# Two convolution layers on eight cores: a fourth partition block of the band buffer carries one more tap in late strips

## What was changed

In strips 42 to 59 SyncE issues four more copies. They fill the fourth block of 32 partitions of `band` with the rows one down and two columns on, which is the window of tap 5 (row offset 1, column offset 2). The matmuls with column offset 0 then read 128 partitions instead of 96, with tap 5's diagonal in the fourth block. VectorE's list of a strip loses tap 5 and has nine instructions in a new order. The fourth block of the diagonals is made once at the start.

```diff
--- before.py
+++ after.py
@@ -45,10 +45,15 @@
 PE_COLUMNS = 2
 
 TAIL = N - 4
+
+
+FOURTH = N - CONV_LEAD - 3
+FOURTH_TAP = 5
 A_TAPS = tuple(3 * dy + dx for dx in range(PE_COLUMNS, 3) for dy in range(3))
 SEED_TAP = 0
 ADDED_TAP = 8
 ORDER = "BBBBBABABA"
+FOURTH_ORDER = "BBBBABBBA"
 
 
 def vector_ops(n):
@@ -57,8 +62,9 @@
         return [(1, tap, 4 * q, 4) for tap in range(SEED_TAP + 1, ADDED_TAP) for q in range(2)]
     if n >= TAIL:
         return [(1, tap, 0, PS) for tap in range(SEED_TAP + 1, ADDED_TAP)]
-    taps = {"A": iter(A_TAPS), "B": iter(range(SEED_TAP + 1, ADDED_TAP))}
-    return [(int(which == "B"), next(taps[which]), 0, PS) for which in ORDER]
+    fourth = n >= FOURTH
+    taps = {"A": iter([tap for tap in A_TAPS if not fourth or tap != FOURTH_TAP]), "B": iter(range(SEED_TAP + 1, ADDED_TAP))}
+    return [(int(which == "B"), next(taps[which]), 0, PS) for which in (FOURTH_ORDER if fourth else ORDER)]
 
 
 def count_ops():
@@ -69,6 +75,15 @@
 
 
 OPS_BEFORE = count_ops()
+
+
+def fourth_copy(n):
+    return FOURTH <= n < TAIL
+
+
+def band_copies(n):
+
+    return sum(16 if fourth_copy(m) else 12 for m in range(n % BAND_RING, n + 1, BAND_RING))
 
 
 def taps_done(n, c):
@@ -285,6 +300,13 @@
                     sp.dma_start(band[QUAD * dy:QUAD * dy + QUAD, n % BAND_RING, g],
                                  plane[QUAD * g:QUAD * g + QUAD, 0, top:top + PS, :]).then_inc(band_in[n % BAND_RING], 16)
 
+            def copy_fourth(n):
+                top = PS * (n % RING) + 1
+                for g in range(4):
+                    sp.dma_start(band[3 * QUAD:4 * QUAD, n % BAND_RING, g].rearrange("p r w -> p (r w)")[:, 0:PS * (W + 2) - 2],
+                                 plane[QUAD * g:QUAD * g + QUAD, 0, top:top + PS, :].rearrange("p r w -> p (r w)")[:, 2:PS * (W + 2)]
+                                 ).then_inc(band_in[n % BAND_RING], 16)
+
             def upper_rows(n):
                 sp.wait_ge(kept, 4 * n + 3)
                 sp.wait_ge(top_padded, n // RING + 1)
@@ -292,6 +314,8 @@
                     sp.wait_ge(started, n - BAND_RING + 1)
                 copy_rows(n, 0)
                 copy_rows(n, 1)
+                if fourth_copy(n):
+                    copy_fourth(n)
 
             def lower_rows(n):
                 strip_ready(sp, n, 0)
@@ -308,7 +332,7 @@
             sp.dma_start(sq[:, :, :], square).then_inc(first_weights, 16)
             sp.dma_start(w0_sb, w0).then_inc(first_weights, 16)
             for dst, src in ((pick_sb, pick), (fft_sb, fft), (w_out_sb[:, :], w_out), (w_in_sb[:, :], w_in),
-                             (w_dw_sb[:, :, :], w_dw.rearrange("(c p) t -> p c t", p=HID)), (w_band_sb[0:3 * QUAD, :], w_band)):
+                             (w_dw_sb[:, :, :], w_dw.rearrange("(c p) t -> p c t", p=HID)), (w_band_sb[:, :], w_band)):
                 sp.dma_start(dst, src).then_inc(weights_in, 16)
             for g in range(STRIPS // 2, X_RING):
                 load(g)
@@ -676,11 +700,12 @@
 
             def pe_taps(n, q, rows, columns):
 
-                pe.wait_ge(band_in[n % BAND_RING], 192 * (n // BAND_RING + 1))
+                pe.wait_ge(band_in[n % BAND_RING], 16 * band_copies(n))
                 for dx in range(columns):
+                    deep = 4 * QUAD if dx == 0 and fourth_copy(n) else 3 * QUAD
                     for g in range(4):
-                        last = nc.tensor.matmul(rows[QUAD * g:QUAD * g + QUAD], diagonals[0:3 * QUAD, 4 * dx + g, :],
-                                                band[0:3 * QUAD, n % BAND_RING, g, 4 * q:4 * q + 4, dx:dx + W],
+                        last = nc.tensor.matmul(rows[QUAD * g:QUAD * g + QUAD], diagonals[0:deep, 4 * dx + g, :],
+                                                band[0:deep, n % BAND_RING, g, 4 * q:4 * q + 4, dx:dx + W],
                                                 start=(dx == 0), stop=(dx == columns - 1))
                 return last
 
@@ -785,13 +810,13 @@
             nc.vector.memset(plane[:, :, :, W + 1:W + 2], 0.0).then_inc(vector_cleared, 1)
             dve.wait_ge(first_weights, 16 * 2)
             dve.wait_ge(weights_in, 16 * WEIGHT_LOADS)
-            for dy in range(3):
+            for dy in range(4):
                 last = nc.vector.tensor_copy(blocks[QUAD * dy:QUAD * dy + QUAD, :],
                                              ident[QUAD * dy:QUAD * dy + QUAD, QUAD * dy:QUAD * dy + QUAD])
             last.then_inc(vector_cleared, 1)
             dve.wait_ge(vector_cleared, 3)
-            nc.vector.tensor_tensor(diagonals[0:3 * QUAD], blocks[0:3 * QUAD].unsqueeze(1).broadcast_to([3 * QUAD, 12, QUAD]),
-                                    w_band_sb[0:3 * QUAD].unsqueeze(2).broadcast_to([3 * QUAD, 12, QUAD]),
+            nc.vector.tensor_tensor(diagonals[:, :, :], blocks[:, :].unsqueeze(1).broadcast_to([4 * QUAD, 12, QUAD]),
+                                    w_band_sb[:, :].unsqueeze(2).broadcast_to([4 * QUAD, 12, QUAD]),
                                     ALU.mult).then_inc(diagonals_done, 1)
             dve.wait_ge(side_full, USES[-1, "G"])
             nc.vector.tensor_copy(gains[:, :], side[:, 0:2 * HID]).then_inc(side_free, 1)
@@ -956,7 +981,8 @@
         "w0": w0,
         "w_in": np.concatenate([a["L1_conv_w_in"].T] * 2, 0),
         "w_dw": a["L1_conv_w_dw"].reshape(2 * HID, TAPS),
-        "w_band": taps.transpose(2, 1, 3, 0).reshape(TAPS // 3 * QUAD, 12),
+        "w_band": np.concatenate([taps.transpose(2, 1, 3, 0).reshape(TAPS // 3 * QUAD, 12),
+                                  np.concatenate([taps[:, :, FOURTH_TAP // 3, FOURTH_TAP % 3].T] * 3, 1)], 0),
         "fft": a["L1_conv_fft_params"].reshape(2 * HID, 5 * PS).T,
         "w_out": a["L1_conv_w_out"].T,
     }
```

## The program it belongs to

```python
def reference(x, L0_w, w_in, w_dw, fft_params, w_out):      # x: 32 x 64 x 128 x 128, f32
    x = x + conv3x3(binarize(group_norm(x)), binarize(L0_w))
    v = group_norm(x)                                       # 32 groups of 2 channels
    h = einsum('oc,bchw->bohw', w_in, v)                    # 64 -> 256 channels
    h = irfft2(rfft2(patches_8x8(h)) * fft_params)          # each 8 x 8 patch on its own
    h = depthwise_conv3x3(h, w_dw)                          # 9 taps for each channel
    x1, x2 = split(h, 2, axis=1)                            # two halves of 128 channels
    return x + einsum('oc,bchw->bohw', w_out, gelu(x1) * x2)
```

## Baseline

| | |
|---|---|
| time, median of 3 | 987.66 us (986.98 to 1039.88) |
| time of the profiled execution | 987.73 us |
| its span on the slowest core | 985.9 us (cores: 981.0 to 985.9) |
| mean granted clock of the cores | 0.986 to 0.991 |
| TensorE matmul busy | 919.1 us (93%) |
| VectorE busy | 842.7 us (85%), 753 instructions |
| ScalarE busy | 695.4 us (71%) |
| GpSimd busy | 723.3 us (73%) |
| copies into `band` | 768 of 130 KB, median 2.5 us from issue to landing |

### Profiler output for the unedited kernel

One profiled execution on the slowest core, in us unless ns is written; L12 is line 12 of the kernel. 1 busy time (PEld: TensorE's weight loads), 2 busy tenths in 40 slices (PEclk: granted clock), 3 DMA queues, 4 the chain that ended last, 5 costly groups with the idle time before them and its releaser, 6 DMA issues.

```text
span 985.9 us, 18673 instructions; the slowest of 8 cores (981.0 to 985.9 us)
## 1 busy us (share of the span) xinstructions
PE 919.1 (93%) x6814; PEld 530.0 (54%) x6814; DVE 842.7 (85%) x753; ACT 695.4 (71%) x1018; POOL 723.3 (73%) x379
## 2 busy tenths in 40 slices
PE   0889999999999999999999999999999999999975
PEld 0246555555556555655555565556555555566521
DVE  0563999989889998998889999999999999999866
ACT  3735877877687778777767777777677777777632
POOL 0002688878888898888789888988788888888752
PEclk9999999999999999999999999999999999999977
DMA  9908667877677888576667665575566666665651
GB/s 195 220 3 187 139 154 171 187 163 164 154 165 163 175 188 176 129 166 147 138 140 172 150 148 133 124 159 134 118 144 153 152 141 148 140 151 133 141 136 33
DMA packets 123550, 146.24 MB, mean 148 GB/s; under 512 B 16500, under 2 KB 98628, under 8 KB 123460
## 3 DMA queue, kind: packets, MB, share of 16 engines
q1 hardware_dynamic: 123460, 145.04, 66.2%
HBM read 25.96 MB, written 16.78 MB: 43 GB/s over the span
## 4 chain that ended last, share of the span: by engine, by line
POOL 64%; issue 21%; PE 9%; SPq 2%; DVE 1%; ACT 1%; DMA 1%; POOLq 0%; ACTq 0%; DVEq 0%
POOL filtered L369 22%; POOL second L376 14%; POOL gate L382 14%; POOL X L386 8%; POOL X L390 6%; PE sums L682 2%; PE fresh L673 2%; SPq L304 2%; PE sums L635 1%; PE sums L631 1%; PE mixed_h L664 1%; DVE sums L851 1%; DMA w_band_sb<-in_w_band 1%; PE side L651 0%; PE side L707 0%
## 5 line engine op out<-in xcount | busy, mean ns | idle before, releaser
L851 DVE SCALAR_TENSOR_TENSOR sums<-plane,w_dw_sb,sums 128x1024 f32<-128x1024 f32 (+1 forms) x510 | 632.0, 1273 | 85.1 <-ACT sums L511 76.7
L673 PEld LDWEIGHTS fresh<-sq,filtered 128*128 128x128 f32 x2048 | 247.8, 191 | 99.8 <-issue 93.8
L673 PE MATMUL fresh<-sq,filtered 128*128 128x128 f32 x2048 | 294.6, 287 | 4.6 <-ACT plane L489 3.8
L369 POOL TENSOR_TENSOR filtered<-copied_h,gains 128x1024 f32<-128x1024 f32 x122 | 289.7, 2374 | 4.2 <-PE fresh L673 2.5
L682 PE MATMUL sums<-band,diagonals 96*32 96x512 f32 x2064 | 241.0, 609 | 11.8 <-DVE gate L851 5.6
L489 ACT COPY plane<-fresh 128x512 f32<-128x512 f32 x256 | 151.1, 590 | 61.1 <-PE fresh L673 51.8
L386 POOL TENSOR_TENSOR X<-projected,X 128x512 f32<-128x512 f32 x63 | 81.0, 1286 | 147.2 <-ACT projected L538 147.2
L382 POOL TENSOR_TENSOR gate<-second,gate 128x1024 f32<-128x1024 f32 x63 | 148.8, 2361 | 10.0 <-ACT gate L526 0.8
L376 POOL TENSOR_TENSOR second<-product,second 128x1024 f32<-128x1024 f32 x63 | 150.6, 2391 | 0.9 <-ACT product L516 0.9
L664 PE MATMUL mixed_h<-w_in_sb,spectra 64*128 64x256 f32 x1024 | 145.2, 402 | 1.0 <-DVE filtered L826 1.0
L478 ACT COPY copied_h<-mixed_h 128x1024 f32<-128x1024 f32 x122 | 122.8, 1006 | 32.8 <-PE mixed_h L664 32.8
(11 more groups left out here) (82 smaller groups left out, 709.7 us busy)
## 6 DMA issues: line engine op xcount, KB each, us to landing
band<-plane SPq DMA_DIRECT2D x768, 130.0 KB, 2.5
X<-in_x SPq DMA_DIRECT2D x64, 256.0 KB, 5.8
result<-X SPq DMA_DIRECT2D x126, 128.0 KB, 2.5
stat_x<-in_x SPq DMA_DIRECT2D x32, 256.0 KB, 6.7
filtered<-in_w SPq DMA_DIRECT2D x1, 288.0 KB, 7.2
sq<-in_square SPq DMA_DIRECT2D x1, 256.0 KB, 7.0
result<-X SPq DMA_DIRECT2D x4, 64.0 KB, 2.1
w_in_sb<-in_w_in SPq DMA_DIRECT2D x1, 128.0 KB
```

The lines of the kernel that those rows point to most:

```text
L369: nc.gpsimd.tensor_tensor(filtered[:, u % UNITS, :, :], copied_h[:, u % 2, :, :], gains[:, :].unsqueeze(1).broadcast_to([128, 4, 2 * HID]) ...
L673: last = nc.tensor.matmul(fresh[:, r, :], filtered[:, u % UNITS, 2 * (r % 2) + r // 2, HID * c:HID * c + HID], to_pixels, start=True, stop ...
L851: nc.vector.scalar_tensor_tensor(out=goes, in0=window(n, c, tap, row, rows), scalar=w_dw_sb[:, c, tap:tap + 1], in1=there, op0=ALU.mult, o ...
```

## Measured

Change in run time: -0.68%.

The changed kernel takes 981.37 us where the kernel before takes 987.57 us (medians of six runs each). The ratio of the times is 0.9932, with a 95% interval of 0.9916 to 0.9948: faster by 0.7%, and by less than 2%. So the medians are 6.2 us apart, but the gain by the ratio is 6.7 us of 987.57. The profiled executions have spans of 979.4 and 985.9 us.

What follows compares the result with a forecast made beforehand. The prediction took VectorE's 12.8 us a strip as the bound, passing to TensorE at 12.62 us. Only TensorE's wait, 0.32 us in each of 18 strips, about 5.8 us, comes off 987.57 us: 982.0 us predicted, range 977 to 988 us.

Steps and rivals of the forecast that it cites:

- VectorE needs 12.8 us of a strip: In strips 42 to 59 before the change, ten vector taps of about 1.28 us were said to fill VectorE for 12.8 us.
- The limit passes to TensorE at 12.62 us: In strips 42 to 59, with VectorE down to about 11.5 us, TensorE's own 12.62 us a strip was to set the pace.
- 0.32 us a strip, 5.8 us in all: Gain in strips 42 to 59: only TensorE's wait goes, 4.5 us in 14 strips, 0.32 each, times 18 about 5.8 us.
- Nothing more is gained in the last four strips: The four strips behind strips 42 to 59 were to stay as before, with no further gain.
- The deeper matmuls are free: In strips 42 to 59 eight of a strip's sixteen matmuls deepen from 96 to 128 partitions; TensorE gets no more matmuls.
- The copies are hidden: On SyncE's queue, 16 copies and two stores take some 11.2 of 12.62 us; lower rows still land ahead of the band taps.
- the strongest way to a slower kernel: Fuller queue and engines stretch issue and landing by 3.5 us beyond 2.7 us slack; TensorE waits 0.8 us in 18 strips, about 1002 us.

## Review

### Why the prediction was right, and which of its steps were off

The main cause of the result is the vector tap taken away in each of the 18 late strips, because TensorE no longer waits for VectorE's last tap of the first half. With that tap put back, VectorE's taps in their old order and everything else of the change kept, the kernel took 988.41 us, the time of before (987.58 us in the same series, ratio 1.0001); with the tap gone but without the copies that pay for it, it took 980.76 us, about the time of the full change (981.37 us). The forecast was 982.0 us.

- **VectorE needs 12.8 us of a strip.** This step was mis-sized. It took ten times the length of one of VectorE's ten tap instructions. By the starts, in the kernel before, ten taps take 12.54 us (820.56 to 833.10), since neighbours of different halves overlap by 0.08 us. TensorE's round is 12.55 us, so no engine alone explains 13.03 us a strip. What explains it is a loop. TensorE starts a strip with the band taps, its share of the first half; ScalarE, in order behind work that follows TensorE's, gives the seed (its first product of the second half, to which VectorE adds) 0.5 us later; only then does VectorE begin, and 12.54 us later TensorE may write the next strip's sums: 13.1 us. In every second strip TensorE was late enough for the seed to be ready, and the wait fell away, hence the alternation of about 12.6 with 13.2 or 13.5 us. The nine taps left were put at 11.5 us and took 11.47, partly by luck: one tap less shortened VectorE's run by 1.07 us and not by 1.28.
- **The limit passes to TensorE at 12.62 us.** Right in kind, 0.07 us too long. The strip from which this floor was read, 807.39 to 820.01 us of the kernel before, was taken as free of waits, but VectorE's last tap ended at 819.95 and TensorE started at 820.01. The eight matmuls in front are recorded as 1.16 us long in both kernels; the band taps follow their start by 1.16 us there (818.85 to 820.01) and by 1.08 in the kernel after (815.64 to 816.72). Without waits the round is 12.55 us. With eight taps instead of nine it stayed at 12.55 and the kernel took 980.75 us, so TensorE is the limit.
- **0.32 us a strip, 5.8 us in all.** That was TensorE's idle time of 4.5 us in 14 strips, carried over to 18. Measured: 234.48 - 227.73 = 6.75 us in these strips, 6.7 us by the ratio of the times. The difference of 0.95 us is the 0.07 us just named, 1.2 us in 17 strips, that no idle time in the profile showed, less 0.3 us for the strip with the statistics, which was counted like the others and won nearly nothing (14.07 to 14.04).
- **Nothing more is gained in the last four strips.** Right: 62.2 and 62.1 us from there to the end.
- **The deeper matmuls are free.** Right: 604 ns for the first eight records of a strip at 96 deep before and at 128 deep after, 590 to 592 ns behind them at either depth, and the time did not fall when the depth went back to 96 together with the copies.
- **The copies are hidden.** Right in outcome, too generous in slack. The forecast gave 16 copies and two stores 11.2 us of 12.62 and so left the queue 1.4 us a strip, with the last old copies, the lower rows, going out 2 us late and arriving 2.7 us early. But SyncE waited only 8.0 us from 720 to 900 us, under 0.6 a strip, and in one strip the lower rows went 5.1 us late (812.23 for 807.13). The last of the four was issued about 814.06; with the median landing of 2.4 us that makes 816.5, and TensorE started on them at 816.72 without waiting. What was missed is that a copy's issue takes 1.1 to 2.1 instead of 0.6 us now and then. With four more copies a strip the kernel took 1018.57 us, and 1018.37 us when these carried a quarter of the bytes: the strongest way to a slower kernel that was named, a fuller queue, was real and one step away. Its price was not added up rightly: a wait of 0.8 us in each of 18 strips, 14.4 us, was put on top of the time of before, 1002 us, where the waits for VectorE that the change removes are still counted; on top of the forecast of 982.0 it gives 996.4.

Was it the new order of the taps? No: the order changed alone, with all ten taps kept, so that the seed's last condition came a tap earlier, made the kernel slower, 990.25 us, since taps of the same half in a row start 1.32 us apart and those of different halves 1.20. The nine taps of the change were run in one order only.

Not settled is what makes single issues take up to 2.1 us: no wait of SyncE in the profile goes with them, and no run looked into it. It was not tried either to issue the extra copies from a second engine. The Trainium skill, "DMA: Bandwidth & Descriptors", section "Issuing engines are not separate DMA queues", says that a second issuing engine saves only the time of the issue, which it calls usually small beside the transfer. Here an issue is 0.6 us beside 2.4 us from issue to landing, and 22 of them outlast the strip, so it is just this time that would have to be saved; the measurement decides on the "small".

### What to carry to other kernels

Where two engines hand a buffer to and fro, compare the round of each by the starts of its instructions, not by the sum of their lengths, and add the wait with which each round begins; a short idle time on the fuller engine is then what a cut can win, and the fuller engine's own round is the floor. Before adding small copies, count the issues on the queue for one round, and add the single issues that take up to 2.1 us: here the step from 18 to 22 a strip of 12.55 us turned hidden copies into a loss of about 36 us. A gain paid for with copies ends when the other engine's round is reached, so a further tap moved off VectorE would have bought nothing in these strips.

### What was not expected of the hardware

- SyncE's issue of a copy takes 0.59 us by the median for 32 KB as for 130 KB, and single ones, in the three traces read for it (the kernels before and after, and the one with four more full copies) about one in 18 to 28, take 1.1 to 2.1 us without any wait shown. The issues can outlast the strip without the DMA engines being full: 0.74 busy in the kernel with the quarter copies.
- A scalar_tensor_tensor of 128 x 1024 f32 is recorded with 1.27 to 1.29 us, but the next starts after 1.20 us if it works on another sum and after 1.32 us if it needs the one just written.
- In the kernel with eight extra copies TensorE idled 2.97 us for the band (to 808.62 us) and the matmuls behind that took 5.29 us for what takes 3.65 otherwise; the granted clock was 0.52 from 808.5 to 810 and 0.50, which is 1.2 GHz, from 810 to 812, and 1.00 again from 812 on. Its mean from 800 to 880 us was 0.96, where the kernel after had 1.00. So a wait on TensorE can cost more than its own length.
